# High and low keys side by side as one stationary operand of the score matmuls

### What does this kernel compute?

```python
# x: 32 x 64 x 512, ctx: 32 x 64 x 512, 32 heads on 8 key/value heads, head size 128
def xattn(query, kv, Wq, bq, Wkv, bkv, Wo, bo):
    q = (query @ Wq + bq).reshape(B, L, NKV, G, HDIM)
    k_, v_ = jnp.split(kv @ Wkv + bkv, 2, axis=-1)
    k = k_.reshape(B, Lk, NKV, HDIM)
    v = v_.reshape(B, Lk, NKV, HDIM)
    scores = jnp.einsum('blkgd,bmkd->bkglm', q, k) * scale
    attn = jax.nn.softmax(scores, axis=-1)
    o = jnp.einsum('bkglm,bmkd->blkgd', attn, v).reshape(B, L, NHEAD * HDIM)
    return o @ Wo + bo

x = x + xattn(layernorm(x), ctx, ...)
x = x + layernorm(x) @ (W * mask).T
```

### What was edited?

The high and the low keys of a sequence stand side by side in one stationary operand of 128 columns (in the even sequences high first, in the odd ones low first). A sequence takes two matmuls, with the high and with the low queries, and has 128 rows of output: 64 from the high keys, 64 from the low ones. That makes 16 matmuls a step for 24, and the product of the low parts is now computed as well. Even and odd sequences go to different banks, so that a step's scores take four banks for two; two of these are also banks of the attention output. ScalarE copies the rows of the low keys to SBUF, onto the partitions of the high ones; VectorE adds the rows of the high keys to them, and turns the sum from SBUF. The keys' copy and subtraction are made in two halves each. Waits of TensorE follow the new sharing of banks.

```diff
         q_lo = sb("q_lo", [P, GT // L, GQ, L], F32R)
-        k_hi = sb("k_hi", [P, GT // L, P], F32R)
-        k_lo = sb("k_lo", [P, GT // L, P], F32R)
+        k_both = sb("k_both", [P, GT // L, 2, L], F32R)
...
         probsT = sb("probsT", [P, 2, 512])
+        scoresT = sb("scoresT", [P, 2, 512])
         pT_hi = sb("pT_hi", [P, NT, 2 * P], F32R)
...
-        B_K, B_Q, B_VT, B_V, B_S = 1, [2, 0, 3, 1], 2, 0, [3, 1]
+        B_K, B_Q, B_VT, B_V, B_S = 1, [2, 0, 3, 1], 2, 0, [(3, 4), (1, 5)]
         B_O = B_Y = [6, 7, 4, 5]
...
         v_mm, v_hi_done, v_ready = sem("v_mm"), sem("v_hi_done"), sem("v_ready")
-        k_zeroed = sem("k_zeroed")
-        s_mm, turned = sem("s_mm"), sem("turned")
+        s_mm, low_out, scores_out, turned = sem("s_mm"), sem("low_out"), sem("scores_out"), sem("turned")
         max_done, max_swapped, max_full, shifted = sem("max_done"), sem("max_swapped"), sem("max_full"), sem("shifted")
...
-        def own_keys(k):
-
-            return k[:, :, 0:L]
-
-        def in_own_rows(k, b):
-
-            start = b * P - (b % 2) * L
-            return k[:, :, :].rearrange("p b m -> p (b m)")[:, start:start + P]
+        def k_part(part, e):
+
+            return k_both[:, :, :, :].rearrange("p (c e) two m -> p c e two m", e=2)[:, :, e, part if e == 0 else 1 - part, :]
+
+        def keys_of(e, psum):
+            return psum.rearrange("p (c e m) -> p c e m", e=2, m=L)[:, :, e, :]
+
+        def keys(b):
+
+            return slice(b * L, (b + 1) * L)
...
                                     base=0, pattern=[[-1, P]], channel_multiplier=1).then_inc(ident_ready, 1)
-            nc.gpsimd.memset(f32(k_hi[:, :, :]), 0.0).then_inc(k_zeroed, 1)
-            nc.gpsimd.memset(f32(k_lo[:, :, :]), 0.0).then_inc(k_zeroed, 1)
...
                     act.wait_ge(bias_set, G + 1)
-                copy(own_keys(k_hi), bank(B_K).rearrange("p (b l) -> p b l", l=L), bias_now[:, GQ:GQ + 1]).then_inc(k_hi_done, 1)
+                for e in range(2):
+                    copy(k_part(0, e), keys_of(e, bank(B_K)), bias_now[:, GQ:GQ + 1]).then_inc(k_hi_done, 1)
...
+
+            def low_scores_out(S, i):
+
+                act.wait_ge(s_mm, S * 2 + (i + 1))
+                for e in range(2):
+                    copy(scoresT[keys(e), i, :], bank(B_S[i][e])[keys(1 - e), :]).then_inc(low_out, 1)
...
                     vT_part(S + 1)
+                    low_scores_out(S + 1, 0)
                     v_hi_part(S + 1)
+                    low_scores_out(S + 1, 1)
                     if ctx_due:
...
             copy(wkv_hi[:, 1, :, :], wkv_stage[:, 1, :, :]).then_inc(qkv_hi_done, 1)
-            act.wait_ge(k_zeroed, 2)
             k_hi_part(0, 0, 0)
...
             vT_part(0)
+            low_scores_out(0, 0)
             ctx_hi_parts(1, (3,))
             v_hi_part(0)
+            low_scores_out(0, 1)
             xT_hi_parts(1)
...
             def k_lo_part(S):
-                dve.wait_ge(k_hi_done, S + 1)
-                low(own_keys(k_lo), bank(B_K).rearrange("p (b l) -> p b l", l=L), own_keys(k_hi), bias_now[:, GQ:GQ + 1]).then_inc(k_ready, 1)
+                dve.wait_ge(k_hi_done, S * 2 + 2)
+                for e in range(2):
+                    low(k_part(1, e), keys_of(e, bank(B_K)), k_part(0, e), bias_now[:, GQ:GQ + 1]).then_inc(k_ready, 1)
...
                 n = S * 2 + (i + 1)
-                dve.wait_ge(s_mm, n)
-                nc.vector.transpose(probs[:, i, :, :].rearrange("p x m -> p (x m)"), bank(B_S[i])).then_inc(turned, 1)
+                for e in range(2):
+                    dve.wait_ge(low_out, S * 4 + i * 2 + (e + 1))
+                    nc.vector.tensor_tensor(scoresT[keys(e), i, :], bank(B_S[i][e])[keys(e), :], scoresT[keys(e), i, :],
+                                            ALU.add).then_inc(scores_out, 1)
+                dve.wait_ge(scores_out, S * 4 + i * 2 + 2)
+                nc.vector.transpose(probs[:, i, :, :].rearrange("p x m -> p (x m)"), scoresT[:, i, :]).then_inc(turned, 1)
                 dve.wait_ge(turned, n)
...
-                for c in (2 * i, 2 * i + 1):
-                    o = bank(B_S[i])[:, (c % 2) * 256:(c % 2) * 256 + 256]
-                    terms = [(k, q, b) for b in (2 * c, 2 * c + 1) for k, q in ((k_hi, q_hi), (k_lo, q_hi), (k_hi, q_lo))]
-                    for t, (k, q, b) in enumerate(terms):
-                        mm = nc.tensor.matmul(o, in_own_rows(k, b), q[:, b, :, :].rearrange("p h l -> p (h l)"),
-                                              start=t == 0, stop=t == len(terms) - 1)
+                for b in range(4 * i, 4 * i + 4):
+                    o = bank(B_S[i][b % 2])[:, (b // 2 % 2) * 256:(b // 2 % 2) * 256 + 256]
+                    for part, q in enumerate((q_hi, q_lo)):
+                        mm = nc.tensor.matmul(o, k_both[:, b, :, :].rearrange("p two m -> p (two m)"),
+                                              q[:, b, :, :].rearrange("p h l -> p (h l)"), start=part == 0, stop=part == 1)
                 mm.then_inc(s_mm, 1)
...
-            def project_out(S):
+            def project_out(S, more):
                 for j in range(NT):
                     pe.wait_ge(o_ready, S * 4 + (2 if j < 2 else 4))
+                    if more and j >= 2:
+                        pe.wait_ge(scores_out, S * 4 + (6 if j == 2 else 8))
                     product(bank(B_Y[j]), [((o_hi[:, j, h, :, :].rearrange("p b l -> p (b l)"),
...
                     pe.wait_ge(ctx_ready, (filled + 1) * KT)
-                    pe.wait_ge(turned, S * 2 + 2)
+                    pe.wait_ge(scores_out, S * 4 + 4)
                     proj_k(m)
...
                 if more:
-                    pe.wait_ge(k_ready, S + 2)
+                    pe.wait_ge(k_ready, S * 2 + 4)
                     proj_q(m, 3)
                     pe.wait_ge(q_ready, S * GQ + 2 * GQ)
+                    pe.wait_ge(o_ready, S * 4 + 4)
                     scores(0)
...
                     pe.wait_ge(wo_ready, G + 1)
-                project_out(S)
+                project_out(S, more)
                 if not more:
...
             proj_q(0, 2)
-            pe.wait_ge(k_ready, 1)
+            pe.wait_ge(k_ready, 2)
             proj_q(0, 3)
...
             scores(1)
+            pe.wait_ge(scores_out, 4)
             turn_x(1)
```

More of the change, by code:

```diff
@@ L185, in rest @@
             return wo_stage[:, :, :] if u < NG else acc_group(u - NG)
-        def keys(b):
-            return slice(b * L, (b + 1) * L)
         def place(r):
```

### Where does the old version spend its time?

How to read it: one execution, slowest core, us unless ns; L and a number is a source line. 1 busy time by engine, 2 the same in 40 slices (tenths; PEclk the granted TensorE clock), 3 DMA queues, 4 the chain that set the end, 5 groups by cost and what they waited for, 6 DMA issues and landing times.

```text
span 1150.2 us, 15278 instructions
## 1 busy us (share of the span) xinstructions
PE 1110.2 (97%) x5824; PEld 932.5 (81%) x5824; DVE 826.4 (72%) x1462; ACT 407.7 (35%) x613; POOL 229.4 (20%) x89
## 2 busy tenths in 40 slices
PE   5899999999999999997989999999999999999998
PEld 4688888888888888886868888888888888888777
DVE  5787575767677575789768677575868677577974
ACT  4343433333333433334433333423333333434310
POOL 4350211212120211213152030211212030211100
PEclk9899999999999999999989999999999999999989
DMA  6510010101011011201352011010102011002024
GB/s 192 181 61 35 36 55 36 55 36 55 0 58 33 36 55 73 64 0 67 144 179 78 1 41 51 36 55 36 55 26 65 0 39 53 36 0 83 1 74 146
DMA packets 49830, 66.93 MB, mean 58 GB/s; under 512 B 4176, under 2 KB 22096, under 8 KB 49808
## 3 DMA queue, kind: packets, MB, share of 16 engines
q1 hardware_dynamic: 49728, 66.38, 16.9%
q0 software_dynamic: 80, 0.26, 0.1%
HBM read 60.34 MB, written 6.29 MB: 58 GB/s over the span
## 4 chain that ended last, share of the span: by engine, by line
PE 88%; DVE 8%; ACT 1%; DMA 1%; issue 0%; POOL 0%; SPq 0%
PE ps L775 75%; PE ps L817 7%; PE ps L828 4%; PE ps L807 1%; PE ps L785 1%; DVE x_stage L575 1%; DMA ctx_stage<-ctxT 1%; DVE acc L668 1%; DVE far_max L616 1%; DMA x_stage<-x 1%; DVE full_sum L637 1%; DVE far_sum L616 0%; DVE stats L546 0%; DVE row_max L610 0%; DVE xT_lo L529 0%
## 5 line engine op out<-in xcount | busy, mean ns | idle before, releaser
L530 DVE SCALAR_TENSOR_TENSOR q_lo<-ps,bias_now,q_hi 128x512 fp32r<-128x512 f32 x128 | 95.6, 749 | 163.8 <-ACT q_hi L369 163.8
L775 PE MATMUL ps<-xT_hi,wq_hi 128*128 128x512 f32 x512 | 202.9, 396 | 0.9 <-DVE xT_lo L529 0.9
L775 PE MATMUL ps<-wo_hi,o_hi 128*128 128x512 f32 x512 | 199.7, 390 | 0.0
L775 PE MATMUL ps<-xT_lo,wq_hi 128*128 128x512 f32 x512 | 199.6, 390 | 0.0
L775 PE MATMUL ps<-wo_lo,o_hi 128*128 128x512 f32 x512 | 199.6, 390 | 0.0
L775 PE MATMUL ps<-wo_hi,o_lo 128*128 128x512 f32 x512 | 199.2, 389 | 0.0
L775 PE MATMUL ps<-xT_hi,wq_lo 128*128 128x512 f32 x512 | 199.2, 389 | 0.0
L318 POOL TENSOR_TENSOR wo_lo<-wo_stage,wo_hi 128x2048 fp32r<-128x2048 f32 x16 | 73.9, 4617 | 531.3 <-ACT wo_hi L369 531.3
L369 ACT ACTIVATE q_hi<-ps,bias_now 128x512 fp32r<-128x512 f32 x128 | 87.7, 688 | 159.9 <-PE ps L775 159.8
L369 ACT ACTIVATE pT_hi<-probsT 128x512 fp32r<-128x512 f32 x64 | 39.2, 633 | 226.7 <-DVE probsT L648 226.7
L775 PEld LDWEIGHTS ps<-xT_hi,wq_hi 128*128 128x128 f32 x512 | 96.2, 188 | 24.7 <-issue 1.4
(11 more groups left out here) (97 smaller groups left out, 1877.8 us busy)
## 6 DMA issues: line engine op xcount, KB each, us to landing
wo_stage<-wo SPq DMA_DIRECT2D x16, 1024.0 KB, 5.0
wq_stage<-wq SPq DMA_DIRECT2D x15, 1024.0 KB, 5.9
wkv_stage<-wkv SPq DMA_DIRECT2D x32, 256.0 KB, 2.9
acc<-x SPq DMA_DIRECT2D x4, 1024.0 KB, 5.4
ctx_stage<-ctxT SPq DMA_DIRECT2D x12, 256.0 KB, 3.2
x_stage<-x SPq DMA_DIRECT2D x3, 1024.0 KB, 6.7
out<-acc SPq DMA_DIRECT2D x2, 1024.0 KB, 6.2
x_stage<-out SPq DMA_DIRECT2D x2, 1024.0 KB, 7.2
```

The costliest lines, as they stand in the source:

```text
L530: return nc.vector.scalar_tensor_tensor(out=o, in0=psum, scalar=bias, in1=f32(hi), op0=ALU.add, op1=ALU.subtract)
L775: mm = nc.tensor.matmul(o, a, b, start=(3 * n + i == 0), stop=(3 * n + i == last))
```

### How long did it take before?

| | before |
|---|---|
| time, median of 3 runs | 1150.09 us (1146.21 to 1152.45) |
| the profiled execution's own time, its span | 1152.11 us, 1150.2 us |
| busy share: TensorE, VectorE, ScalarE, GpSimd | 97%, 72%, 35%, 20% |
| chain that ended last | TensorE 88%, VectorE 8%, ScalarE 1% |
| of it the score matmuls (L817) | 7% |
| granted TensorE clock, mean | 0.988 |
| TensorE's turning of x (L785), waiting for VectorE's normed x and acc | 17.3 us in 3 waits, 12.1 us in 4 |
| TensorE's attention (L828), waiting for VectorE's pT_lo | 1.6 us in 1 wait |

### What happened to the run time?

The kernel now needs 0.89% more time.

The changed kernel takes 1160.15 us (median of 5 runs, 1157.39 to 1161.68) against 1150.09 us: the ratio is 1.0089, 95% interval 1.0057 to 1.0122. It is slower by nearly one per cent, where a gain of 22 us had been forecast. The span of the profiled execution went from 1150.2 to 1156.8 us.

A forecast was written before the change was run, and what follows sets the result against it. The prediction took TensorE, busy 97% of the span, to bound the loop: 1150 - 30.5 (fewer matmuls) + 4 (prologue) + 4 (refill steps) = about 1128 us, between 1118 and 1144 us.

The forecast's parts named there:

- TensorE's saving: In each loop step: 8 of 24 score matmuls go, at 0.119 us each; 0.95 us a step, 30.5 us over 32.
- The longer softmax: VectorE's softmax chain: copies and adds of about 0.68 us each make it 2.0 and 1.3 us longer, 3.3 us together.
- The step that failed: In the loops: pT_lo has 4.3 us of slack before attention, some 0.5 us is left, so nothing should wait.
- Outside the loops: No slack there: about 4 us more in the prologue and about 4 us together in the refill steps.
- the refill term: Refill steps, where TensorE already waits for VectorE: the longer chain counts, about 4 us together.
- The way to slower that was named: In every step the longer chain overruns its slack by, say, 2 us: about 1184 us; chance of slower 0.08.

### Why was the prediction wrong?

**The main cause.** The change takes 8 matmuls a step from TensorE and makes the softmax longer, and the longer softmax holds up the next head's query weights. ScalarE splits these weights (wq_hi) behind the exponentials in its program order, and GpSimd's 4.6 us for their low part (wq_lo) come after that. TensorE then waited for wq_lo 14 times, once in each pair of loop steps, 21.6 us together. With the split alone moved ahead of the exponentials, the changed kernel took 1134.95 us instead of 1160.15 us, with no such wait in the loops, and 31.46 us in every loop step. The same move in the kernel before left it at 1151.03 us, beside 1147.57 us for the unedited one. So the loops gained nothing, and what the copies and adds cost outside the loops made the kernel slower. By the runs: 28.7 us saved by the 16 matmuls (1147.57 to 1118.9 us with neither copies nor adds), 16.0 us paid for copies and adds outside the loops, and 14 x 1.83 = 25.6 us given back in the loops, 12.9 us to the slow side. Measured were 12.6 us against 1147.57 us, the kernel before beside these runs, and 10.1 us against 1150.09 us, the kernel before beside the changed one; the single profiled executions are 6.6 us apart (1150.2 and 1156.8 us). The kernel before alone varied from 1141.26 to 1151.92 us, so that the three terms are no more exact than a few microseconds.

**TensorE's saving: right.** It was forecast as 0.95 us a step, 30.5 us in all, from the pace of 0.119 us a matmul. The step fell from 32.37 to 31.46 us wherever TensorE did not wait, which is 0.91 us. With 16 matmuls and neither copies nor adds the kernel took 1118.9 us, 28.7 us less than the one before.

**The longer softmax: its size right.** An add was put at about 0.68 us, from the adds into acc of 679 ns, and took 687 ns. The chain was forecast to be 3.3 us longer; from the first score matmul to the second turn of the scores it grew by 3.15 us (6.73 for 3.58). That attention's input (pT_lo) would still be in time was right too: in the loops TensorE never waited for it.

**The step that failed.** The prediction measured the slack of the softmax at one consumer only, attention, found 4.3 us, and said that nothing in the loop should wait. That step failed: it left out a second consumer. The softmax releases a second thing halfway through: when the exponentials are done, ScalarE is free for wq_hi. The slack on that branch was already in the trace of before: wq_lo ended at 470.89 us, and the query projection that reads it started at 472.30 us, 1.41 us later. From the first score matmul to the end of wq_lo it took 470.89 - 455.37 = 15.52 us before, and 474.80 - 457.13 = 17.67 us after, 2.15 us more. (It is not 3.15 because the copies of the maximum, which took 1.78 us beside GpSimd's work before, now take 0.79 us.) TensorE itself reached the projection 0.91 us earlier. Slack 1.41 - 2.15 - 0.91 = -1.65 us, and TensorE lost 1.70 us there from matmul to matmul, and 0.13 us more in the first matmuls behind the gap.

**Why the loops came out even.** Per pair 2 x 0.91 = 1.82 us was saved and 1.83 us was lost: 64.74 us before, 64.76 us after. That the two are equal is chance. In the changed kernel the pair is a ring of work in series: the query projection and TensorE's stream up to the scores of the following step (47.0 us), the softmax to the exponentials, wq_hi and wq_lo (17.7 us), and the next projection. With a third matmul for each sequence put back and the adds kept, the pair grew to 66.17 us and the kernel took 1180.29 us. Had the pair been set by VectorE beside TensorE, the added matmuls would have cost nothing.

**Outside the loops: too low.** For the prologue 4 us was forecast, and 4 us for the refill steps, where new tokens are normed and turned. Two kernels whose loop steps both take 31.46 us, one with the copies and adds (and the weights' split moved ahead) and one without, differ by 16.0 us. By the starts of their output projections 3.6 us of this lies ahead of the first one, near the forecast 4 (but this stretch came out 1.7 us longer in the kernel before, too, when its split was moved), and 6.0, 2.1 and 4.1 us in the stretches of the refill steps, 12.2 us for the forecast 4. Of these, 4.1 us are in the last step: no projection of a next step stands there between the scores and attention, so that the longer chain is waited for in full: TensorE's wait for pT_lo is 5.7 us with the copies and adds and 2.4 us without (1.6 us before the change). Not all of the 16 us are waits. The profiled executions of the two kernels are 15.8 us apart (1132.3 and 1116.5 us); TensorE's waits add up to 47.6 and 36.9 us, 10.7 us apart, and the other 5.1 us are its busy time, 1081.6 against 1076.5 us for the same 5568 matmuls, as its granted clock was lower behind the longer waits (0.983 and 0.992 in the mean). With copies and adds TensorE waited 7.0 us for acc in the first refill step, and from 530 to 538 us its granted clock was 0.50, the lower of its two levels (1.2 GHz); without them its waits there were at most 2.3 us, and the clock stayed at 1.00. The forecast had no term for this. With the refill term put right the forecast 1128 us becomes about 1136 us, near the 1134.95 us of the kernel with the early split.

**The way to slower that was named** was that the longer softmax overruns its slack by 2 us in every step, for 1184 us. It was the right kind, an overrun, of 1.65 us, but at another consumer than attention, the only one whose slack had been looked at, and only in every second step.

### What carries over to other kernels?

Before lengthening a chain, list everything that is released along it, work that merely stands behind it in an engine's program order included, and take the slack of each from the trace: the end of the producer against the start of the consumer. Here the consumer that was looked at had 4.3 us, and the one that was not had 1.4 us. A faster engine uses up slack as well: each microsecond taken from TensorE's stream is one less on every branch beside it, and independent work such as the split of weights can go ahead of the chain in an engine's order where its own slack is short. Where the slack sufficed, in the kernel before, the same move gained nothing.

### What was not expected of the hardware?

VectorE's four small copies (32 x 32) took 0.79 us together alone, and 5.17 us (before) and 5.04 us (after) beside GpSimd's 4.6 us subtraction of the weights. With the subtraction moved ahead of the maximum's copies, those took 4.90 us, and the sum's copies fell to 0.79 us: the stall goes where GpSimd's work goes, and lasts until that work ends. A reduction of VectorE that ran beside GpSimd's work took 0.69 us, as elsewhere. The Trainium skill, page "SBUF — State Buffer", section "Who interferes with whom", says that VectorE and GpSimd share one pair of ports as an exclusive lock, which copies in a two-port mode need and reductions never do, and that the later of the two blocks fully. These traces agree (4.90 to 5.17 us for the copies, 0.69 us for the reduction). For this reason the longer softmax was partly paid back: moved past GpSimd's earlier subtraction, the maximum's copies got 1.0 us shorter (0.79 us for 1.78).
